# A window-attention and mixture-of-experts block: waits between two passes counted from a table, sums loaded into other buffers, scatters issued in pairs

### What does this kernel compute?

```python
x = x + window_attention(layer_norm_over_channels(x))   # x is (8, 128, 32, 32); windows of 8 x 8, one head of 128
t = tokens(x)                                            # 8192 tokens of 128 values
u = layer_norm(t)
gate = u @ wg                                            # 16 experts
top_w, top_idx = softmax(top_k(gate, 2))
t = t + sum over the 2 choices k of top_w[k] * ((silu(u @ w0[e]) * (u @ w1[e])) @ wo[e]),  e = top_idx[k]
```

### What was edited?

1. Ring of 16 slots in place of 20 (`XRING`).
2. A table of 2 x 16 numbers, `left_i`: for each pass and each ring slot, how high `y_out` of that slot stands when the tiles with rows have been scattered. POOL makes a constant part (`left_k`), PE the total of tiles with rows (`T_ALL`), DVE the sum rounded down to 16 (three small instructions in `tables`). Ahead of tile 79, and behind tile 157, SP reads 16 of these numbers, one register at a time, and waits for them (`rows_left`).
3. The sums go to buffers that are free during the second pass: nine chunks over `rows`, two over `xn`, five to a new buffer `s_in2`. SP waits for the rest of the scatters at the very end.
4. Weights arrive by eight DMAs of four experts each; period 0 splits 4 experts (`SPLIT0` = 4), so one more period, the 12th, splits one.
5. In a batch, POOL's scatters wait in pairs: the second and fourth pair for a chunk's queries (`q_ok`), the third for its normalised transpose (`xnt_ok`); the counts of the next batch (`counts`) stand ahead of the fourth pair instead of ahead of the batch.

```diff
-XRING = 20
-SPLIT0 = 5
+XRING = 16
+EP = SPLIT0 = 4
...
-        s_in = w_hi[:, :, :].bitcast(F32).rearrange("p e n -> p (e n)").rearrange("p (n j d) -> p n j d", n=NCH, j=TPC)
+        TAIL1 = RB * TB * (ROW1 + E) // (TPC * D)
+        s_in1 = rows[:, :, :, :].rearrange("p b j n -> p (b j n)")[:, 0:TAIL1 * TPC * D].rearrange(
+            "p (n j d) -> p n j d", n=TAIL1, j=TPC)
+        s_in2 = sb("s_in2", [P, NCH - TAIL1 - 2, TPC, D])
+
+        def s_in(n):
+            return (s_in1[:, n, :, :] if n < TAIL1 else xn[:, n - TAIL1, :, :] if n < TAIL1 + 2
+                    else s_in2[:, n - TAIL1 - 2, :, :])
...
-            for k in range(2):
-                es = slice(k * (E // 2), (k + 1) * (E // 2))
+            for k in range(E // EP):
+                es = slice(k * EP, (k + 1) * EP)
...
+            def rows_left(k):
+
+                sp.wait_ge(left_ok, 1)
+                left = []
+                for u in range(XRING):
+                    least = (NT + k * TL + XRING - 1 - u) // XRING * 16
+                    most = (TL + k * TL + XRING - 1 - u) // XRING * 16
+                    left.append(sp.value_load(left_i[0:1, 2, k, u:u + 1], min_val=least, max_val=most))
+                for u in range(XRING):
+                    sp.wait_ge(y_out[u], left[u])
+
...
-                    for w in range(XRING):
-                        sp.wait_ge(y_out[w], len(range(w, TL, XRING)) * 16)
+                    rows_left(0)
...
+            rows_left(1)
+            s_v = s_dram[0:N, :].rearrange("(n p j) d -> p n j d", j=TPC, p=P)
+            for n in range(NCH):
+                sp.dma_start(s_in(n), s_v[:, n, :, :]).then_inc(s_got[n], 16)
             for u in range(XRING):
                 sp.wait_ge(y_out[u], len(range(u, TILES, XRING)) * 16)
-            s_v = s_dram[0:N, :].rearrange("(n p j) d -> p n j d", j=TPC, p=P)
-            for n in range(NCH):
-                sp.dma_start(s_in[:, n, :, :], s_v[:, n, :, :]).then_inc(s_got[n], 16)
...
                 for j in range(TB):
+
+                    n = min(2 * m + 7 + j // 4, NCH)
+                    if j % 2 == 0 and m == LAST:
+                        past(pool, xhi_ok, j // 2)
+                    elif j % 4 == 2:
+                        pool.wait_ge(q_ok, n)
+                    elif j == 4:
+                        pool.wait_ge(xnt_ok, n)
+                    if j == 6:
+                        counts(m + 1)
                     pool.indirect_dma_start(
...
+                pe.matmul(T_ALL, ones_f[0:E, 0:32], nt_f[:, 0, :], start=True, stop=True)
...
+                left = then(dve.tensor_tensor(left_i[:, 0, :, :], T_ALL[0:1, :].unsqueeze(2).to_broadcast([1, 2, XRING]),
+                                              left_k[:, :, :], ALU.add))
...
+                left = then(dve.tensor_scalar(left_i[:, 1, :, :], left_i[:, 0, :, :], 4, None, ALU.logical_shift_right))
+                after(left)
+                dve.tensor_scalar(left_i[:, 2, :, :], left_i[:, 1, :, :], 4, None,
+                                  ALU.logical_shift_left).then_inc(left_ok, 1)
```

More of the change, by code:

```diff
@@ L63, in emit @@
     assert CAPT * (E - 1) + NT <= 2048
+    assert XRING == 16
     assert FULL <= FULL_AT * TB - (E - 1) and FULL % GR == 0 and FULL > XRING and FULL_AT % 2 == 1
@@ L153, in emit @@
         exp_at = sb("exp_at", [1, 2, TL], I32)
+        left_k = sb("left_k", [1, 2, XRING])
+        left_i = sb("left_i", [1, 3, 2, XRING], I32)
         row_at = sb("row_at", [1, 2, TL], I32)
@@ L181, in emit @@
         T_END, T_SUM, T_UPTO = SP_[0:32, 0:2 * E], SP_[0:E, 2 * E:2 * E + 2], SP_[0:E, 2 * E + 2:2 * E + 4]
+        T_ALL = SP_[0:32, 2 * E + 4 + 4 * TL:2 * E + 6 + 4 * TL]
         T_ROW = SP_[0:32, 2 * E + 4:2 * E + 4 + 4 * TL]
         wqk_in = sem("wqk_in"); wov_in = sem("wov_in"); b_in = sem("b_in"); wg_in = sem("wg_in")
-        e_in = [sem(f"e_in{k}") for k in range(2)]; e2_in = sem("e2_in"); e_hi = sem("e_hi"); e_lo = sem("e_lo")
+        e_in = [sem(f"e_in{k}") for k in range(E // EP)]; e2_in = sem("e2_in"); e_hi = sem("e_hi"); e_lo = sem("e_lo")
         x_in = [sem(f"x_in{n}") for n in range(6)]
@@ L205, in emit @@
         full_sum = sem("full_sum"); full_ok = sem("full_ok"); full_upto = sem("full_upto"); full_done_ok = sem("full_done_ok")
-        full_row = sem("full_row"); full_row_ok = sem("full_row_ok"); full_expert_ok = sem("full_expert_ok")
+        full_row = sem("full_row"); full_row_ok = sem("full_row_ok"); full_expert_ok = sem("full_expert_ok"); left_ok = sem("left_ok")
         pads1_in = sem("pads1_in"); pads2_in = sem("pads2_in")
@@ L239, in emit @@
         LN2 = 3
-        CONST0, CONST1 = 8, 8 + 12
+        CONST0, CONST1 = 8, 8 + 13
         def at_root(n):
@@ L394, in _, with counts @@
             make(pool.memset(gap0[:, :], float(CAPT)))
+            count(left_k[:, :, :], [[TL, 2], [-1, XRING]], base_=XRING - 1)
             assert made.count == CONST1
             count(iota_r[:, :, :], [[0, 2], [P, TL]])
-            for m in range(NBAT):
-                b = m % RB
+            def counts(m):
                 if m < LAST:
@@ L415, in _ @@
                                        ALU.add).then_inc(carry_ok, 1)
+            counts(0)
+            for m in range(NBAT):
+                b = m % RB
                 past(pool, sc[b], m // RB * TB * 16)
@@ L712, in _ @@
                 for j in range(TPC):
-                    mm = pe.transpose(bank[n % 2][:, tiles[j]], s_in[:, n, j, :], ident[:, :])
+                    mm = pe.transpose(bank[n % 2][:, tiles[j]], s_in(n)[:, j, :], ident[:, :])
                 mm.then_inc(ot_ps, 1)
@@ L803, in high_parts @@
                 for e in split_in(i):
-                    act.wait_ge(e_in[e // (E // 2)], 2 * 16)
+                    act.wait_ge(e_in[e // EP], 2 * 16)
                     act.copy(w_hi[:, e, :], w01[:, e, :]).then_inc(e_hi, 1)
```

### What does the profiler show before the change?

How to read it: one execution, slowest core, us unless ns; L and a number is a source line. 1 busy time by engine, 2 the same in 40 slices (tenths; PEclk the granted TensorE clock), 3 DMA queues, 4 the chain that set the end, 5 groups by cost and what they waited for, 6 DMA issues and landing times.

```text
span 437.6 us, 9336 instructions
## 1 busy us (share of the span) xinstructions
PE 374.4 (86%) x2581; PEld 307.4 (70%) x2581; DVE 303.2 (69%) x1101; ACT 268.2 (61%) x778; POOL 234.7 (54%) x286
## 2 busy tenths in 40 slices
PE   4698887888876489999999999679999999999373
PEld 4476676666755348888888888458888888888242
DVE  4578999999986865766767667326767676676163
ACT  2688888887883136666666666336666666666100
POOL 7000055665575577776666666606666676666400
PEclk9999999999997558999999999969999999999886
DMA  7999999740110176777655532265454454421299
GB/s 231 365 350 197 160 152 149 223 149 26 39 51 31 49 158 161 200 210 203 178 140 141 141 117 86 99 175 162 141 145 131 127 152 133 140 64 49 99 351 348
DMA packets 56151, 68.07 MB, mean 156 GB/s; under 512 B 7588, under 2 KB 44328, under 8 KB 55800
## 3 DMA queue, kind: packets, MB, share of 16 engines
q1 hardware_dynamic: 45136, 43.13, 42.6%
q0 software_dynamic: 8368, 20.03, 13.3%
q10 hardware_dynamic: 2600, 4.33, 2.6%
HBM read 37.03 MB, written 36.65 MB: 168 GB/s over the span
## 4 chain that ended last, share of the span: by engine, by line
PE 62%; DVE 21%; DMA 7%; ACT 4%; SPq 3%; issue 2%; POOL 0%; POOLq 0%; DVEq 0%
PE bank L657 9%; PE bank L660 9%; PE bank L658 9%; PE bank L676 8%; PE bank L677 8%; PE bank L649 4%; PE bank L666 4%; PE bank L665 4%; DMA w_hi<-token_sums 3%; DMA w<-in_L_ffn_w 2%; DVE x_sb L1070 2%; DVE st L1016 2%; DVE st L1007 2%; SPq L345 2%; PE bank L492 2%
## 5 line engine op out<-in xcount | busy, mean ns | idle before, releaser
L1215 DVE SCALAR_TENSOR_TENSOR hid<-bank,late,sil 128x256 f32<-128x256 f32 x158 | 76.4, 484 | 73.6 <-ACT sil L841 72.4
L436 POOL DMA_INDIRECT token_sums<-late x79 | 76.5, 968 | 51.5 <-DVE late L1226 48.4
L841 ACT ACTIVATE sil<-bank,late 128x256 f32<-128x256 f32 x158 | 75.0, 475 | 46.0 <-PE bank L660 46.0
L432 POOL DMA_INDIRECT rows_second<-late x79 | 76.6, 970 | 35.9 <-DVE late L1224 30.7
L424 POOL DMA_INDIRECT rows_first<-rows,slot x64 | 63.5, 992 | 38.8 <-issue 16.8
L847 ACT COPY hT<-bank 128x256 f32<-128x256 f32 x158 | 59.1, 374 | 32.3 <-PE bank L666 31.3
L657 PE MATMUL bank<-w_hi,x_hi 128*128 x158 | 77.6, 491 | 1.1 <-ACT x_hi L836 1.1
L676 PEld LDWEIGHTS bank<-w_sb,hT 128*128 128x128 f32 x316 | 48.2, 190 | 29.2 <-issue 28.7
L660 PE MATMUL bank<-w_hi,x_lo 128*128 x158 | 64.3, 407 | 0.0
L676 PE MATMUL bank<-w_sb,hT 128*128 x316 | 61.8, 277 | 2.2 <-ACT hT L847 2.2
L658 PE MATMUL bank<-w,x_hi 128*128 x158 | 63.5, 402 | 0.0
(11 more groups left out here) (181 smaller groups left out, 663.3 us busy)
## 6 DMA issues: line engine op xcount, KB each, us to landing
late<-rows_second SPq DMA_DIRECT2D x79, 129.5 KB, 2.3
late<-rows_first SPq DMA_DIRECT2D x79, 66.5 KB, 2.5
w<-in_L_ffn_w SPq DMA_DIRECT2D x4, 1024.0 KB, 11.2
w_hi<-token_sums SPq DMA_DIRECT2D x16, 256.0 KB, 6.3
out<-x_sb ACTq DMA_DIRECT2D x16, 256.0 KB, 7.1
rows_second<-nobody_second SPq DMA_DIRECT2D x16, 129.5 KB
nobody_first<-late SPq DMA_DIRECT2D x1, 2061.5 KB, 21.4
x_sb<-in_x SPq DMA_DIRECT2D x1, 2048.0 KB, 13.6
```

What stands on the lines that cost most here:

```text
L432: pool.indirect_dma_start(out=xs2_dram, out_offset=bass.IndirectOffsetOnAxis(ap=xg[:, u, 0:1].bitcast(I32), axis=0), in_=xg[:, u, TOK:TOK ...
L436: pool.indirect_dma_start(out=s_dram, out_offset=bass.IndirectOffsetOnAxis(ap=xg[:, u, TOK:TOK + 1].bitcast(I32), axis=0), in_=xg[:, u, YA ...
L841: act.activation(sil[:, t % 2, :], bank[2 + t % 2][:, 0:M], ACT.Silu, scale=xg[:, t % XRING, RS:RS + 1]).then_inc(sil_ok, 1)
L1215: dve.scalar_tensor_tensor(out=hid[:, t % 2, :], in0=bank[2 + t % 2][:, M:2 * M], scalar=xg[:, t % XRING, RS:RS + 1], in1=sil[:, t % 2, :] ...
```

### What were the times without the change?

| | us |
|---|---|
| median of 3 runs | 437.34 (437.17 to 438.48) |
| the profiled execution | 439.65 |
| its span, first to last instruction | 437.6 |
| PE busy | 374.4 (86%) |
| DVE busy | 303.2 (69%) |
| ACT busy | 268.2 (61%) |
| POOL busy | 234.7 (54%) |

### Faster or slower?

Faster: a run takes 4.5% less time than it did.

| | before | after |
|---|---|---|
| median of 4 runs (us) | 437.25 (436.90 to 438.48) | 417.95 (416.83 to 419.32) |
| the profiled execution | 439.65 | 416.83 |
| its span | 437.6 | 415.1 |

The ratio after to before is 0.9548, with a 95% interval of 0.9525 to 0.9571: about 19.8 us of 437. The forecast was 416.6.

A forecast was written before the change was run, and what follows sets the result against it. DVE was taken to bound the front stage, PE both passes, empty tiles' scatters the stops. Savings 1.7 + 5.8 + 2.0 + 11.2 = 20.7 us from the 437.34 median gave 416.6 us, range 412.2 to 421.6.

The forecast's parts named there:

- the stop: Between the passes: PE's 5.8 us of waiting behind the scatters of empty tiles go.
- the clock: Second pass's fill: without the gap PE's clock stays at 2.4 GHz, 2.0 us saved, bounds 0 and 2.7.
- The register loads: SP, ahead of tile 79 and of the sums: 0.5 us a load, 8 us a set, all hidden.
- The dear rival: Single-word loads on SP cost 1.75 us and 0.2 more, 31 us a set: 453.7 us, slower; chance 0.05.
- the one in between: SP's register loads cost 1.1 us each, so later gathers and sums save only 10.4 us: 426.9 us; chance 0.07.
- Tail: Behind the last tile: loads of the sums start at 401.0 instead of 412.23; 11.2 us saved, bounds 9.9 and 12.1.
- by supply: Tail's end from a first chunk, 15 more at DVE's 0.7 us and 3.9 us behind the last add: 425.5.
- by traffic: Tail's end from the old 25.4 us after the first load, plus 1.3 for empty tiles' scatters: 427.7.
- Front stage: Up to about 156 us: early queries gain 2.4, period 12's split costs 0.69; net 1.7, bounds -0.7 and 2.9.
- The early copy: Front stage's start: quarter weights land earlier, queries copied at about 15.7 instead of 18.11; 2.4 us gained.
- The further split in period 12: Front stage: one more low part on DVE, the bound there, costs 0.69 us.
- The pairs and the counts: Front stage: pairs given nothing; counts clear of DVE's `dm` might save 1.6 us, rival 415.0, chance 0.08.

The follow-up runs named there:

- u_mid: The changed kernel with SP's wait between the passes for all 79 tiles again, empty ones included: 425.98 us, ratio 0.9726.
- more_loads2: The changed kernel with 16 further register loads, with bounds checks, ahead of each set of 16: 431.37 us, ratio 0.9844.
- u_tail: The changed kernel with the wait behind the last tile for all tiles again, sums still in the other buffers: 428.14 us, ratio 0.9768.
- quarter_add: The changed kernel with PE transposing and DVE adding only 128 of each chunk's 512 columns in the tail: 418.04 us, ratio 0.9523.
- no_empty: The changed kernel without the scatters of the last 8 tiles, 150 to 157, which hold no rows: 417.37 us, ratio 0.9524.
- u_weights: The changed kernel with weights in halves and five splits in period 0 again: 418.75 us, ratio 0.9566.
- b_weights: The kernel before with only weights in quarters and four splits in period 0: 435.01 us, ratio 0.9936.
- b_ring16: The kernel before with only a ring of 16 slots in place of 20: 438.05 us, ratio 1.0003.
- u_pairs: The changed kernel with counts ahead of each batch and no waits between its scatters again, except in the last batch: 418.12 us, ratio 0.9554.
- a_again: The changed kernel once more, nothing edited: 418.05 us, ratio 0.9539 to the kernel before.
- b_again: The kernel before once more, nothing edited: 437.80 us, ratio 0.9996.

### Why was the prediction right, step by step?

**Between the passes: 7.8 forecast, 7.9 by u_mid.** Both halves were right: the stop 6.0 (5.8), the clock 2.2 (2.0). More_loads2 shows the clock's half a second time. Whenever PE stands still there, the fill's clock falls (0.56, 0.58, 0.52), and when PE goes straight on it stays at 1.00, though the drain is as thin as it was.

**The register loads: 0.5 us forecast, 0.59 measured, hidden in both places.** The forecast had 0.77 and 0.71 us as the prices at which the cover would be gone. The traces leave 3.3 us and 2.1 us over 16 loads, which puts these points at about 0.8 and 0.7. More_loads2 went past them, and the time answered. The dear rival is out, and the one in between (1.1 us) with it: the slow price of SP's blocks of eight is not a price of single loads, which cost the same in both passes. The Trainium skill ("DMA: Bandwidth & Descriptors", section "Latency and other measured facts") has about 600 ns as the least for a register load. The load alone took 270; its 600 fit the step from one load to the next, with the two register instructions in between.

**Tail: 11.2 forecast, 10.1 by u_tail, 9.9 between the traces.** The mechanism and the start of the reads were right; the size was off, and this is most of the 1.35 us by which the forecast was short. The step that was mis-sized: between 425.5 "by supply" and 427.7 "by traffic" I leaned to the first and took 426.4, since the stores would have the DMA engines nearly to themselves. In the time of the old trace the end came at 427.7 (415.1 and the 12.6 us of shift). In the terms of the supply, the 12.0 us from the first transpose to the end of the last add measured 12.5, and the 3.9 us from there to the end measured 5.6. Nor had "well over half" of the sums been read at the first transpose, but 2.17 of 4.2 MB. Quarter_add shows that the supply side hardly matters, and no_empty that the traffic's working was not quite right either: in its trace the 1.3 us for empty scatters did not come back when they were left out. That 427.7 met the end is in part luck.

What holds nearly, whatever PE and DVE do meanwhile, is the length from the first load to the end, 25.4 us before and 26.7 after. What made it 1.3 us longer no run shows by an edit of its own. But it goes along with the first store: in the six executions in which that issues 4.6 to 4.8 us behind the first load, the length is 25.0 to 25.6 us; in quarter_add it is 9.3 and 26.1, and in the seven with 10.0 to 10.2 the length is 26.4 to 27.1.

**Front stage: 1.7 forecast; 0.7 undone and 2.8 alone by the medians, each with 1 us of uncertainty or more; about 2.1 by the traces.** The early copy came as forecast (15.75). DVE's additions to `x_sb` cut the front stage of all fourteen executions into parts:

- The first addition starts at 22.4 to 24.5 us in the ten with quarter weights, and at 25.3 to 26.6 in the four with halves. The means, 23.6 and 26.0, differ by 2.4 us, the gain that was forecast.
- From the first to the 15th addition it is 105.9 to 106.4 us in all. The further split in period 12 costs 0.2 to 0.3 of them (u_weights 105.9 against 106.0; b_weights 106.4 against 106.1), where the forecast had 0.7.
- The last period takes 8.6 to 10.8 us, at granted clocks of 1.00 to 0.68.

So of the 4.5 us between the two profiled executions, 2.4 are the early copy, and 2.1 are the last period's clock, which differs between executions of one program. The forecast gave that clock nothing. Whether the change makes the longer hold of the clock more likely is open: the period took 8.6 or 8.7 us in five of the ten with quarter weights and in one of the four with halves (b_ring16). The pairs and the counts came out as nearly nothing, 0.1 us by the median and 0.3 by the trace, as the rule that was weighed there has it. The Trainium skill ("SBUF — State Buffer", section "Who interferes with whom") has DVE instructions with two SBUF inputs and GpSimd's reads exclude each other. The trace agrees for `dm` (420 ns beside the counts, 167 without them), and u_pairs shows a part of the loss moving to `eq`. `rows` and `ex`, which have one input, are a copy and a `tensor_scalar`; the same section names both kinds as able to take the ports that DVE and GpSimd share. They slowed down beside the scatters, which the forecast had not weighed.

**The sum.** Undone one by one, the parts give 7.9 + 10.1 + 0.7 + 0.1 = 18.8 us, against 19.8 between a_again and b_again. What is left is within the uncertainty of the small terms, the 0.7 of the weights above all.

### What carries over to other kernels?

A wait for the whole of a batch costs what its empty part takes to finish. Here, where PE stood still for it, it cost a fall of the clock behind it as well. Ask of every barrier which of its members the next reader really needs, and whether the work that finds that out fits under the wait that is left: here 16 register loads had 2 to 3 us to spare, and 16 more cost 13 us (more_loads2). Where transfers set the end, look to the start of the first one: here that was worth 10 us, and lighter compute behind it next to nothing.

### What did the runs show of the hardware?

- The granted clock in the front stage's last period differs between executions of one program. The changed kernel had 1.00 and 8.59 us in one and 0.83 and 9.83 us in the other. Among the other kernels, whose front work there is the same, b_ring16 had 8.59 us and quarter_add 10.82 at 0.68. The start of the first addition differs as well, from 22.4 to 24.5 us with the same front stage. So 2 us between two profiled executions say nothing of a change here.
- Single-word register loads on SP took 0.27 us in both passes, where blocks of eight words took 0.54 or 1.75: eight single loads (2.2 us, an estimate) are close to a slow block.
- Near the end of after, from 402.9 to 411.0 us, nearly nothing but stores ran, at 405 GB/s. The reads ahead of them had moved 4.08 MB in 14.6 us beside the scatters, and in no_empty 4.14 MB without them.
